# Opening of a three-layer graph kernel: who makes the first sums, shifts and score columns, and how much filler TensorE runs

## The chip, the cores and the metric

One Trainium2 chip, eight cores. Each core takes one of the eight graphs (a batch entry) and runs the same program on its own data; the cores share nothing but the chip's memory and power. The time is the device time of the slowest core, in microseconds (us). The engines are TensorE (PE: matmuls and transposes), VectorE (DVE), ScalarE (ACT), GpSimd (POOL) and SyncE (SP, which here only starts DMAs).

## The reference, cut to what matters

```python
x0 = layernorm(x)                                  # (1024, 256) for each core, no gain
for l in range(3):                                 # graph attention layers
    si, sj = x0 @ attn_w[l, :256], x0 @ attn_w[l, 256:]
    s = si[:, None] + sj[None, :] + attn_b[l]
    s = where(s >= 0, s, 0.2 * s)
    p = softmax(where(adj + eye > 0, s, -inf))     # 1024 x 1024
    h = layernorm(x0 + p @ x0) * g1 + beta1
    x0 = layernorm(h + gelu(h @ W1 + b1) @ W2 + b2) * g2 + beta2
x = x + x0
# then an expert stage on x: layernorm, a 256x256 product, a 256-1024-256 expert
# for each half of the rows, one more 256x256 product, gelu, and x is added
```

The dots si and sj of the first layer are not taken from the normalised x but from the raw one: with w a row of weights, dot(layernorm(x), w) = (dot(x, w) - mean * sum(w)) * rstd. So the sum of each weight row (`row_sum`), the mean and rstd of each row of x are needed beside the raw dots.

## The kernel before

The 1024 rows of a core's graph are eight tiles of 128 rows, in two halves of four (`UR = 4`): tiles 0 to 3 are the near half, 4 to 7 the far half. A stage A or B of a layer computes the attention sums of one half of the receiving rows over all eight tiles of sending rows. For each sending tile t: VectorE writes the 128x512 scores (`scores`, L613), the mask is subtracted (`mask` on GpSimd, L387; tiles 0 of A, 3 and 6 of B in the first layer on VectorE itself, L619), ScalarE takes the exponential (`exps`, L1059), and TensorE adds tile t's part into four banks (`aggregate`, L1382). Each engine works through its own instruction list, written out by hand, and semaphores tie the lists together. No planner reorders anything.

What comes ahead of the first exponential is the opening:

- SyncE starts the DMAs in this order: the two halves of x, the eight tiles of the adjacency matrix, the bias and norm rows (`rows_in`), the attention rows of the later layers (`later_rows_in`), weights. ScalarE starts three small ones: the first attention row, the identity, the attention bias.
- TensorE spreads the first attention row over 128 partitions into a bank; ScalarE copies it to `attn_row` (L1178).
- VectorE, per half, takes mean and variance of the rows (L836, L839) and the raw dots with the far weight (index 1, sj; `start_dots`, each a `reduce`, L529). In the first half it also sums the two weight rows (`row_sum`, L844) and makes the shift -mean * rstd for ScalarE (`start_shift`, L542). GpSimd makes rstd (`power`, L345 and L346). Then come sj of all eight tiles (`start_scores`), the second shift, the dots and si of the near half, and `columns(0, 0)`, which makes the 128x4 columns `s8`, `s2` (from sj) and `c8` (from si) of the near half (L549 to L551).
- ScalarE normalises x into X (`start_norm`, L1012: tiles 0 to 3, then 4 and 5), and turns the adjacency tiles into `nbr` as they land (`neighbours`, L1021). GpSimd clears the diagonal block of each (`own_edge`, L378). TensorE transposes each (`turn_neighbours`, L1312) and ScalarE copies the transposes to `nbr_t` (`neighbours_turned`, L1026). After the third and fourth transposition TensorE runs four products whose result nobody reads (`fill`, L1318).
- VectorE takes the masked maximum of sj over each half for receiving tiles 0 to 3 (`row_max`, L529, eight in all, in pairs of a half), from which `guard` makes G and H. TensorE broadcasts H and G as rows (`broadcast`, L1350), ScalarE copies H (`copy_h`, L1033), and the scores need both.
- Between `guard` and the first score VectorE takes the four near-weight dots of the far half, its si, and `columns(0, 1)`.

Then stage A runs. In it the four remaining adjacency tiles pass through the same steps: on ScalarE `neighbours(5)` and `neighbours(6)` stand ahead of the first exponential, `neighbours_turned(4)` and `neighbours(7)` between the first and the second, `neighbours_turned(5)` and the norms of tiles 6 and 7 between the second and the third, `neighbours_turned(6)` between the third and the fourth. TensorE turns one adjacency tile after each of the tiles 0, 1 and 2 of the sums, and waits for the exponential of each next one; after tile 4 it broadcasts for stage B. VectorE takes the row maxima of receiving tiles 4 to 7 between the scores, and after the last score of A it waits for the later rows and takes four dots with them (`score_rows(0)`), ahead of the first score of B.

## Time and profile before

| | us |
|---|---|
| median of 3 runs (range) | 334.36 (334.04 to 334.76) |
| the profiled execution, its own time | 334.37 |
| its span on the slowest core (core 6) | 332.6 |
| spans of the eight cores | 329.6 to 332.6 |
| PE busy on core 6 | 303.6 (91%) |
| DVE, ACT, POOL busy | 271.5 (82%), 232.7 (70%), 206.2 (62%) |

The span runs from the first to the last instruction of a core; the device time is 1.8 us longer. A row of a timeline gives the start, the length, the engine, the line of the kernel, the operation and, in brackets, how long the engine had been idle and what released it. Instructions of VectorE and ScalarE overlap their successors by some 0.08 us, so start-to-start distances are a little shorter than lengths. A 32-bit matmul of the sums shows as two records, so a tile of the sums (four matmuls) is x8. PEclk is the granted clock as a share of 2.4 GHz.

### The profile page before, as it was taken

Reading aid. Unit: us, or ns where it says so; the run is one execution under the profiler, and the core shown is the slowest. Engines: PE = TensorE matmul, PEld = TensorE weight load, DVE = VectorE, ACT = ScalarE, POOL = GpSimd, SP = SyncE. Lnnn points to the kernel's source line nnn. Section 1 sums busy time; section 2 is a strip of 40 time slices with the busy share of each in tenths; the row PEclk is TensorE's granted clock in tenths of the full one; section 3 lists DMA queues with packets and bytes.
Section 4 is the critical chain, followed back from the end, with each engine's and each line's share of the span. In section 5 each row is a group of like instructions: output and inputs, shape, how many; then the busy total and the mean of one; then the engine's idle time right before and its main releaser. Section 6 shows DMA issues by size and latency. Waiting matters only on the chain.

```text
span 332.6 us, 5473 instructions; the slowest of 8 cores (329.6 to 332.6 us)
## 1 busy us (share of the span) xinstructions
PE 303.6 (91%) x1819; PEld 212.9 (64%) x1822; DVE 271.5 (82%) x713; ACT 232.7 (70%) x407; POOL 206.2 (62%) x321
## 2 busy tenths in 40 slices
PE   2367999999999899999999989999999999999995
PEld 0346888568478677846847867784673775455484
DVE  3999798798999889779899988967998867948531
ACT  2797677894687586779368858678928665857842
POOL 1417496797957669757695766979989666600000
PEclk9996999999999999999999999999999999999999
DMA  6999900520110000024112003000520000000101
GB/s 192 254 293 191 314 19 2 175 79 0 63 66 0 0 3 0 1 65 144 48 63 65 1 0 101 28 1 2 164 90 0 1 2 1 2 0 0 63 2 63
DMA packets 11437, 21.28 MB, mean 64 GB/s; under 512 B 1425, under 2 KB 8081, under 8 KB 11282
## 3 DMA queue, kind: packets, MB, share of 16 engines
q1 hardware_dynamic: 11120, 20.88, 21.2%
q8 instruction: 14, 0.23, 0.3%
q10 hardware_dynamic: 290, 0.07, 0.1%
q14 instruction: 13, 0.11, 0.1%
HBM read 19.89 MB, written 1.05 MB: 63 GB/s over the span
## 4 chain that ended last, share of the span: by engine, by line
PE 43%; DVE 25%; POOL 13%; issue 8%; ACT 8%; DMA 1%; DVEq 0%; ACTq 0%
PE agg L1382 10%; PE agg L1422 6%; PE ff L1446 6%; PE work L1422 5%; PE ff L1498 5%; DVE junk L529 4%; DVE prob L613 4%; POOL rstd L346 4%; DVE prob L668 3%; PE ff L1382 2%; DVE w2s L677 2%; POOL var_e L345 2%; PE work L1477 2%; PE work L1498 2%; PE agg L1462 2%
## 5 line engine op out<-in xcount | busy, mean ns | idle before, releaser
L1382 PE MATMUL agg<-X,prob 128*128 128x257 f32 x288 | 68.8, 390 | 5.2 <-ACT prob L1059 5.2
L1446 PE MATMUL ff<-w2s,prob 128*128 128x256 f16 x576 | 64.6, 273 | 0.0
L1382 PEld LDWEIGHTS agg<-X,prob 128*128 128x128 f32 x288 | 54.1, 194 | 15.0 <-ACT prob L1059 7.9
L387 POOL TENSOR_TENSOR prob<-prob,nbr_t 128x512 f32<-128x512 f32 x43 | 51.4, 1216 | 18.6 <-DVE prob L613 18.5
L1446 PEld LDWEIGHTS ff<-w2s,prob 128*128 128x128 f16 x576 | 56.0, 98 | 7.6
L1422 PE MATMUL work<-inT,w1s 128*128 128x512 f16 x192 | 45.5, 379 | 1.5 <-DVE prob L668 0.8
L1422 PE MATMUL agg<-inT,w1s 128*128 128x512 f16 x192 | 45.3, 380 | 1.8 <-DVE prob L668 1.5
L1059 ACT ACTIVATE prob<-prob,s 128x512 f32<-128x512 f32 x48 | 33.5, 715 | 12.5 <-POOL prob L387 12.0
L1012 ACT ACTIVATE h<-h,shift,rstd 128x256 f32<-128x256 f32 x48 | 27.5, 595 | 18.6 <-POOL shift L363 14.0
L346 POOL TENSOR_TENSOR rstd<-var_e,neg_half 128x1 f32<-128x1 f32 (+1 forms) x58 | 35.3, 608 | 4.5
L345 POOL TENSOR_TENSOR var_e<-mv,eps_row 128x1 f32<-128x1 f32 (+1 forms) x58 | 15.4, 265 | 35.6 <-DVE mv L653 11.1
L1422 PEld LDWEIGHTS agg<-inT,w1s 128*128 128x128 f16 x192 | 18.0, 98 | 26.9 <-DVE prob L668 7.0
L1422 PEld LDWEIGHTS work<-inT,w1s 128*128 128x128 f16 x192 | 18.3, 98 | 24.0 <-DVE inT L664 2.1
L1103 ACT ACTIVATE work<-work,bias1s 128x512 f32<-128x512 f32 x32 | 21.3, 666 | 16.7 <-PE work L1422 16.1
L668 DVE TENSOR_TENSOR prob<-work,prob 128x512 f16<-128x512 f32 x32 | 21.8, 682 | 8.6 <-ACT prob L1109 8.6
L613 DVE SCALAR_TENSOR_TENSOR prob<-work,s,hT_rest 128x512 f32<-128x512 f32 x32 | 22.2, 740 | 3.9 <-PE work L1350 2.2
L529 DVE CUSTOM_DVE_ANT_0 junk<-h,attn_row 128x256 bf16<-128x256 f32 x48 | 24.6, 542 | 0.3
L1103 ACT ACTIVATE agg<-agg,bias1s 128x512 f32<-128x512 f32 x32 | 21.3, 665 | 4.9 <-PE agg L1422 3.7
L1382 PE MATMUL ff<-X,prob 128*128 128x257 f32 x96 | 22.7, 387 | 1.0 <-ACT prob L1059 0.9
L668 DVE TENSOR_TENSOR prob<-agg,prob 128x512 f16<-128x512 f32 x32 | 21.6, 679 | 2.3 <-ACT prob L1109 2.2
L404 POOL TENSOR_TENSOR X<-h,row_s 128x256 f32<-128x256 f32 x24 | 19.5, 814 | 5.4 <-ACT h L1012 5.4
L1382 PEld LDWEIGHTS ff<-X,prob 128*128 128x128 f32 x96 | 17.6, 189 | 5.5 <-ACT prob L1059 3.3
(171 smaller groups left out, 574.2 us busy)
## 6 DMA issues: line engine op xcount, KB each, us to landing
chunk<-in_w SPq DMA_DIRECT2D x20, 512.0 KB, 4.4
prob<-in_adj SPq DMA_DIRECT2D x8, 512.0 KB, 13.9
row_s<-in_rows SPq DMA_DIRECT2D x1, 1536.0 KB, 26.7
h<-in_x SPq DMA_DIRECT2D x2, 512.0 KB, 6.1
nbr<-in_x SPq DMA_DIRECT2D x2, 512.0 KB, 4.9
attn_row<-in_attn_rows SPq DMA_DIRECT2D x1, 512.0 KB, 26.8
out<-nbr_t SPq DMA_DIRECT2D x2, 256.0 KB, 2.1
out<-nbr_t SPq DMA_DIRECT2D x4, 128.0 KB, 1.9
```

The lines of the kernel that those rows point to most:

```text
L346: pool.tensor_tensor(rstd[:, which, a:b], var_e[:, which, a:b], neg_half[:, a:b], ALU.pow)\
L387: pool.tensor_tensor(prob[:, 1 - half, t], prob[:, 1 - half, t], nbr_t[:, t, half * U:(half + 1) * U], ALU.subtract)\
L529: junk_steps[slot] = step(dve.tensor_tensor_reduce(junk[:, slot, 0:n], in0, in1, 1.0, start, op0, op1, accum))
L613: dve.scalar_tensor_tensor(prob[:, 1 - half, t], bank[:, 0:U], s8[:, t:t + 1], H_row[:, half], ALU.add, ALU.max)\
L668: dve.tensor_tensor(hid[:, k, 1], hid_bank(u, k)[:, 0:U], hid[:, k, 0], ALU.subtract).then_inc(hid_low, 1)
L1012: act.activation(dst, src, ACT.Identity, scale=rstd[:, which, t:t + 1], bias=shift[:, which, t:t + 1])\
L1059: act.activation(prob[:, 1 - u % HALVES, t], prob[:, 1 - u % HALVES, t], ACT.Exp, bias=s2[:, t:t + 1])\
L1103: act.activation(bank, bank, ACT.Gelu, bias=bias1s[:, stage, k:k + 1], scale=1.0 / (W_SCALE * IN_SCALE)).then_inc(gelu_done, 1)
L1382: ins = pe.matmul(sum_bank[half][r][:, 0:D + 1], prob[:, 1 - half, t, r * P:(r + 1) * P], X[:, t, :], start=(t == 0 or bool(near) and t == ...
L1422: ins = pe.matmul(hid_bank(u, k)[:, 0:U], w1s[:, slot, i, d, k * P:(k + 1) * P], inT[:, half, j, d], start=(d == 0 and i + j == 0), stop=( ...
L1446: ins = pe.matmul(ff[r % 2][:, 0:D], hid[:, k, i, r * P:(r + 1) * P], w2s[:, slot, j, k], start=(k == 0 and i + j == 0), stop=(k == KH - 1 ...
L1498: ins = pe.matmul(y_bank[i][d][:, 0:b - a], w2s[:, slot, j, k, d * P:(d + 1) * P], hid[:, k, i_hid, a:b], start=(k == 0 and i_hid + j == 0 ...
```

## The change

- ScalarE copies the first attention row in two parts, far weight first, and each copy sums its part into `row_sum`; VectorE's sum goes away. VectorE and TensorE wait for both parts.
- The two first shifts go from VectorE to GpSimd, as two small operations each (a product and a multiplication by -1), behind the rstd of the same half.
- `columns` of the first layer is split: `start_rise(half)` makes `c8` of a half, `start_columns` makes `s8` and `s2` of all eight tiles at once, between the far dots and the first score.
- Of the four near-weight dots of the far half three stay ahead of the first score; the fourth, si of that half and its `c8` stand behind the second score.
- The eight first row maxima take another order: the fourth adjacency tile's come last for both halves.
- On GpSimd the diagonal block of adjacency tile 6 is cleared behind the mask of tile 1, not ahead of the mask loop; that of tile 7 stays behind the mask of tile 2.
- On ScalarE `neighbours(6)` stands behind the first exponential, and the norms of tiles 6 and 7 behind the third with its `neighbours_turned(6)`, ahead of the fourth.
- TensorE runs seven filling products after the fourth transposition instead of four, and seven more, into a bank that the sums later start anew, ahead of the first tile of the sums.

```diff
@@ -363,6 +363,12 @@
                 pool.tensor_scalar(shift[:, 1, t:t + 1], mv[:, 1, t, 0:1], rstd[:, 1, t:t + 1], -1.0, ALU.mult, ALU.mult)\
                     .then_inc(shift_ready[1], 1)
 
+            def start_shift(half):
+                a, b = half * UR, (half + 1) * UR
+                pool.wait_ge(rstd_ready[START], half + 1)
+                step(pool.tensor_tensor(shift[:, 0, a:b], mv[:, 0, a:b, 0], rstd[:, 0, a:b], ALU.mult))
+                pool.tensor_scalar(shift[:, 0, a:b], shift[:, 0, a:b], -1.0, 0.0, ALU.mult, ALU.add).then_inc(shift_ready[START], 1)
+
             def front_power(kind, r):
                 power(kind, r, r + 1, r + 1)
 
@@ -435,11 +441,13 @@
             pool.memset(eps_row[:], EPS).then_inc(norm_consts, 1)
             pool.wait_ge(norm_consts, 2)
             power(START, 0, UR, 1)
+            start_shift(0)
             pool.wait_ge(ident_in, 16)
             pool.tensor_copy(ident16[:], ident[:]).then_inc(ident_ready, 1)
             step(pool.tensor_scalar(off_diag[:], ident[:], -1.0, 1.0, ALU.mult, ALU.add))
             power(START, UR, NT, 2)
-            for it in range(NT - 1):
+            start_shift(1)
+            for it in range(NT - 2):
                 own_edge(it)
             for l in range(L):
                 A, B = HALVES * l, HALVES * l + 1
@@ -447,8 +455,8 @@
                     mask(A, t)
                     if l and t == UR:
                         affine(A - 1, UR - 1)
-                    if l == 0 and t == 2:
-                        own_edge(NT - 1)
+                    if l == 0 and t in (1, 2):
+                        own_edge(NT - 3 + t)
                 for t in range(NT):
                     mask(B, t)
                 if l:
@@ -811,9 +819,17 @@
                 for t in range(a, b):
                     reduce(x_raw[:, t], attn_row[:, 0, w], ALU.mult, ALU.add, 0.0, s_raw[:, t, w:w + 1])
 
-            def start_shift(half):
-                dve.wait_ge(rstd_ready[START], half + 1)
-                make_shift(START, half * UR, (half + 1) * UR)
+            def start_rise(half):
+
+                a, b = half * UR, (half + 1) * UR
+                dve.scalar_tensor_tensor(c8[:, a:b], s_ij[:, a:b, 0], attn_bias[:, 0:1], rise_row[:, a:b], ALU.add, ALU.mult)\
+                    .then_inc(cols_ready, 1)
+
+            def start_columns():
+
+                dve.wait_ge(s_ready, NT)
+                step(dve.scalar_tensor_tensor(s8[:], s_ij[:, :, 1], 1.0 - SLOPE, zero_row[:], ALU.mult, ALU.add))
+                need(step(dve.scalar_tensor_tensor(s2[:], s_ij[:, :, 1], SLOPE, zero_row[:], ALU.mult, ALU.add)))
 
             def start_scores(w, a, b):
 
@@ -839,34 +855,29 @@
                     ins = dve.bn_aggr(mv[:, 0, t], stats[:, 0, t])
                 ins.then_inc(var_ready[START], 1)
                 if half == 0:
-                    dve.wait_ge(attn_row_ready, 1)
-
-                    step(dve.tensor_reduce(row_sum[:, 0:1], attn_row[:, 0:1], mybir.AxisListType.X, ALU.add))
+                    dve.wait_ge(attn_row_ready, 2)
                 start_dots(1, half * UR, (half + 1) * UR)
-                if half == 0:
-                    start_shift(0)
 
             start_scores(1, 0, NT).then_inc(s_ready, NT)
-            start_shift(1)
             start_dots(0, 0, UR)
             need(step(start_scores(0, 0, UR)))
 
             dve.wait_ge(bias_in, 16)
-            columns(0, 0)
+            start_rise(0)
             for l in range(L):
                 A, B = HALVES * l, HALVES * l + 1
                 chunks = iter(range(*splits(l)))
                 if l == 0:
-                    for it in range(0, UR, 2):
-                        for half in range(HALVES):
-                            row_max(l, half, it)
-                            row_max(l, half, it + 1)
+                    for half, it in ((0, 0), (0, 1), (1, 0), (0, 2), (1, 1), (1, 2), (0, 3), (1, 3)):
+                        row_max(l, half, it)
                     guard(A)
-                    start_dots(0, UR, NT)
-                    need(step(start_scores(0, UR, NT)))
-                    columns(0, 1)
+                    start_dots(0, UR, NT - 1)
+                    start_columns()
                     scores(A, 0)
                     scores(A, 1)
+                    start_dots(0, NT - 1, NT)
+                    need(step(start_scores(0, UR, NT)))
+                    start_rise(1)
                     for t in range(2, NT):
                         scores(A, t)
                         if t < UR + 2:
@@ -1175,7 +1186,9 @@
             act.wait_ge(far_set, 2)
             table(ACT.Exp)
             act.wait_ge(first_row_spread, 1)
-            act.activation(attn_row[:, 0].rearrange("p w d -> p (w d)"), h_bank[:, 0:2 * D], ACT.Copy).then_inc(attn_row_ready, 1)
+            for w in (1, 0):
+                act.activation(attn_row[:, 0, w], h_bank[:, w * D:(w + 1) * D], ACT.Copy, accum_out=row_sum[:, 0, w:w + 1])\
+                    .then_inc(attn_row_ready, 1)
             for t in range(UR):
                 start_norm(t)
             for it in range(UR):
@@ -1194,12 +1207,13 @@
                 copy_h(A)
                 if l == 0:
                     neighbours(UR + 1)
-                    neighbours(UR + 2)
                 else:
                     for r in range(UR - 1):
                         move_near(l, r)
                 for t in range(UR if l else 0, NT):
                     exps(A, t)
+                    if l == 0 and t == 0:
+                        neighbours(UR + 2)
                     if l and t == UR:
                         move_near(l, UR - 1)
                     if l and UR < t:
@@ -1210,7 +1224,7 @@
                         neighbours_turned(UR + t)
                     if l == 0 and t == 0:
                         neighbours(UR + 3)
-                    if l == 0 and t == 1:
+                    if l == 0 and t == 2:
                         start_norm(UR + 2)
                         start_norm(UR + 3)
                 for t in range(NT):
@@ -1312,10 +1326,10 @@
                     ins = pe.transpose(bank[:, t * P:(t + 1) * P], tile_cols(nbr[:, it], t), ident16[:])
                 ins.then_inc(nbrt_done, 1)
 
-            def fill(count):
+            def fill(count, bank=g_bank[0]):
 
                 for i in range(count):
-                    pe.matmul(g_bank[0][:, 0:U], ident16[:], nbr[:, i % 2, 0:U], start=True, stop=True)
+                    pe.matmul(bank[:, 0:U], ident16[:], nbr[:, i % 2, 0:U], start=True, stop=True)
 
             def s_rows(l, half, a=0, b=UR):
 
@@ -1338,7 +1352,7 @@
                 pe.wait_ge(guard_ready, u + 1)
                 if u == 0:
 
-                    pe.wait_ge(attn_row_ready, 1)
+                    pe.wait_ge(attn_row_ready, 2)
                 if half:
 
                     pe.wait_ge(h_copied, u)
@@ -1539,13 +1553,15 @@
             for it in range(UR):
                 turn_neighbours(it)
                 if it >= 2:
-                    fill(4)
+                    fill(4 if it == 2 else 7)
             for l in range(L):
                 A, B = HALVES * l, HALVES * l + 1
                 if l == 0:
                     broadcast(A)
                     turn_neighbours(UR)
                     s_rows_again(0)
+                    pe.wait_ge(nbrt_ready, 2)
+                    fill(7, agg[1])
                 for t in range(NT):
                     for r in range(UR):
                         aggregate(A, r, t)
```

## Rows read from the trace of the kernel before

**Rows 1.** All cores: span and mean granted clock of TensorE, slowest core 6.
```profile
core 0: 329.6 us, clock 1.000
core 1: 332.5 us, clock 0.995
core 2: 331.1 us, clock 1.000
...
core 4: 331.1 us, clock 1.000
core 5: 331.0 us, clock 1.000
core 6: 332.6 us, clock 0.990
```

**Rows 2.** Timeline, TensorE, core 6: start, length, line, out<-in, xcount, [idle before <-releaser].
```profile
17.18 1.03 PE L1318 MATMUL ff<-nbr,ident 128*128 128x512 bf16 x4
...
22.04 0.65 PE L1350 MATMUL ff<-ident,H 128*128 128x128 f32 x4 [2.17 <-DVE H L581]
...
26.71 3.68 PE L1382 MATMUL agg<-X,prob 128*128 128x257 f32 x8 [1.92 <-ACT prob L1059]
...
35.82 3.89 PE L1382 MATMUL agg<-X,prob 128*128 128x257 f32 x16
...
45.62 0.60 PE L1382 MATMUL ff<-X,prob 128*128 128x257 f32 x2
```

**Rows 3.** Windows, core 6: PE, PEld, DVE, ACT, POOL busy, then PEclk.
```profile
24.00:26.00 2.00, 0.79 (x4) 0.39 (x2) 1.86 (x7) 1.46 (x3) 1.01 (x2) 0.50 1.03 165
```

**Rows 4.** Timeline, TensorE, core 2, whose clock stayed up.
```profile
26.98 2.00 PE L1382 MATMUL agg<-X,prob 128*128 128x257 f32 x8 [2.72 <-ACT prob L1059]
...
29.54 2.00 PE L1382 MATMUL agg<-X,prob 128*128 128x257 f32 x8
...
34.41 3.89 PE L1382 MATMUL agg<-X,prob 128*128 128x257 f32 x16
...
44.22 2.12 PE L1382 MATMUL ff<-X,prob 128*128 128x257 f32 x9
```

**Rows 5.** Timeline, VectorE, core 6, 7 to 26 us.
```profile
7.41 0.65 DVE L844 TENSOR_REDUCE row_sum<-attn_row 128x2 f32<-128x512 f32 x1
...
9.45 0.23 DVE L542 SCALAR_TENSOR_TENSOR shift<-mv,rstd 128x4 f32<-128x4 f32 x1
...
15.81 0.16 DVE L549 SCALAR_TENSOR_TENSOR s<-s_ij,zero_row 128x4 f32<-128x4 f32 x1
...
22.24 0.42 DVE L529 CUSTOM_DVE_ANT_0 junk<-h,attn_row 128x256 bf16<-128x256 f32 x1
...
22.59 0.64 DVE L529 CUSTOM_DVE_ANT_0 junk<-h,attn_row 128x256 bf16<-128x256 f32 x1
...
24.36 0.74 DVE L613 SCALAR_TENSOR_TENSOR prob<-ff,s,hT_rest 128x512 f32<-128x512 f32 x1
25.21 0.69 DVE L619 TENSOR_TENSOR prob<-prob,nbr_t 128x512 f32<-128x512 f32 x1
```

**Rows 6.** Timeline, ScalarE, core 6, 5 to 30 us.
```profile
5.81 0.60 ACT L1178 ACTIVATE attn_row<-ff 128x512 f32<-128x512 f32 x1 [2.18 <-PE ff L1534]
...
21.08 1.16 ACT L1021 ACTIVATE nbr<-prob,far_col 128x1024 bf16<-128x1024 int32 x1
...
23.22 2.18 ACT L1021 ACTIVATE nbr<-prob,far_col 128x1024 bf16<-128x1024 int32 x2
25.93 0.72 ACT L1059 ACTIVATE prob<-prob,s 128x512 f32<-128x512 f32 x1 [0.54 <-DVE prob L619]
...
28.51 0.71 ACT L1059 ACTIVATE prob<-prob,s 128x512 f32<-128x512 f32 x1
```

**Rows 7.** Timeline, ScalarE, core 2, 30 to 34 us.
```profile
30.38 1.08 ACT L1012 ACTIVATE X<-h,shift,rstd 128x256 f32<-128x256 f32 x2
...
32.95 0.71 ACT L1059 ACTIVATE prob<-prob,s 128x512 f32<-128x512 f32 x1
```

**Rows 8.** Timeline, VectorE, core 4: where the later rows arrive.
```profile
37.83 0.43 DVE L529 CUSTOM_DVE_ANT_0 junk<-row_s,attn_row 128x256 bf16<-128x256 f32 x1 [3.05 <-issue]
```

**Rows 9.** Timeline, TensorE, core 4, 49 us.
```profile
49.34 2.00 PE L1382 MATMUL ff<-X,prob 128*128 128x257 f32 x8 [0.17 <-ACT prob L1059]
```

**Rows 10.** Tile act_junk, core 6: engine, op, xcount, ns min/median/max, first and last start.
```profile
L1070 ACT ACTIVATE act_junk<-h x8: 398/417/418, 100.1 to 189.7; 128x256 bf16<-128x256 f32 x8
L1070 ACT ACTIVATION_READ_ACCUMULATOR act_junk<-h x8: 186/187/187, 100.4 to 190.0; 128x1 f32 x8
```

**Rows 11.** Timeline, GpSimd, core 6, 7 to 9 us.
```profile
7.64 0.20 POOL L345 TENSOR_TENSOR var_e<-mv,eps_row 128x4 f32<-128x4 f32 x1 [6.78 <-DVE mv L839]
```

**Rows 12.** Timeline, TensorE, core 1, 27 us.
```profile
27.10 3.39 PE L1382 MATMUL agg<-X,prob 128*128 128x257 f32 x8 [2.57 <-ACT prob L1059]
```

## The prediction, on record before the result

> **What bounds the kernel now.** I read the spans of all cores first. The time is that of the slowest core, and the cores fall in two kinds: cores 1 and 6 end at 332.5 and 332.6 us and are the only ones whose mean clock is below 1; the others end at 331.1 or earlier, cores 2 and 4 at 331.1 [rows 1]. The busy shares say that TensorE bounds the whole (91%), and the chain of waits, read next, shows where the change can act: up to 26.7 us it is VectorE's opening, from there on almost unbroken TensorE. So what counts is when TensorE starts its sums and whether it then runs without a stop.
>
> The timeline of TensorE on core 6 shows three things [rows 2]. The first tile of sums starts at 26.71 and takes 3.68 us. The fourth and fifth start at 35.82, and stage B starts at 45.62. The windows say why the first is slow: the granted clock is 0.50, that is 1.2 GHz, in 24 to 26 us [rows 3]; before it fell TensorE had sat idle 2.17 us ahead of the broadcast at 22.04 and it sat idle 1.92 us more ahead of the sums [rows 2]. On core 2, at 2.4 GHz, a tile takes 2.00 us, the fourth starts at 34.41 and stage B at 44.22 [rows 4]. Span less start of stage B is 332.6 - 45.62 = 287.0 on core 6 and 331.1 - 44.22 = 286.9 on core 2: all that follows costs the same, and a core's span is the start of its stage B plus 287.0.
>
> Then VectorE and ScalarE of the opening [rows 5, 6], since TensorE waits for an exponential, and ScalarE of core 2 [rows 7], to see what holds the second to fourth tiles when the clock is up: one ScalarE instruction stands behind another there. Core 4 has a bound of its own. Its VectorE sat 3.05 us until the later rows arrived at 37.83 [rows 8], its stage B then ran at ScalarE's pace, and TensorE still waited for an exponential at 49.34 [rows 9].
>
> **VectorE's path to H, core 6** [rows 5]. An instruction costs its length less an overlap of 0.08. Removed: the sum of the weight row 0.65 - 0.08 = 0.57; the first shift 0.23 - 0.08 = 0.15; the second about 0.08; and two of the three small columns at 15.81, about 0.2 together. Sum 1.0 us. Against it, the last row maximum now starts from the result of the one just ahead of it, so the overlap is lost: 0.15 at most. Net 0.85. H, which released TensorE at 22.04 [rows 2], comes at 21.15 or so.
>
> What could spoil that: the two summing copies. A 128x256 copy with a sum is 0.42 plus a read of 0.19 [rows 10], less an overlap of 0.08 or so: 0.54 each, 1.1 for both instead of one copy of 0.6. The one copy began at 5.81 [rows 6], so both parts are there at 6.9, before VectorE reaches the dots at 7.41. Cost nothing with 0.5 to spare; without that cover 0.5. The shifts on GpSimd stand behind its rstd; two 128x4 operations are unmeasured as such, and I bound them by 0.3 us (a shift on VectorE is 0.23 [rows 5]) and 1.2 us for a pair. I take 0.6: the 128x4 addition at 7.64 takes 0.20 [rows 11], and there are two with a wait between. VectorE made the first shift only at 9.45, behind its dots, though rstd was ready half a microsecond earlier, so ScalarE's first norm moves by -0.1 to +0.5; behind it stand adjacency tiles that wait for DMA, which hide it. The identity and the second rstd stand behind the shift on GpSimd and have idle time ahead of them. Cost nothing.
>
> **From H to the first exponential** the gain doesn't stay whole, for ScalarE copies H behind `neighbours(4)`, which ends at 21.08 + 1.16 = 22.24 [rows 6]. H is copied from 22.2 to 22.8 instead of from 22.7. VectorE has by then its three dots and the two wide columns: 21.15 + 3 x 0.34 + 0.2 + 0.3 = 22.7. The first score starts at 22.85 instead of 24.36, the exponential at 22.85 + 0.85 + 0.7 = 24.4 instead of 25.93 [rows 5, 6]: 1.5 us earlier, TensorE ready to start at 25.2.
>
> The three dots still stand beside GpSimd's `own_edge`: the dot at 22.59 took 0.64 where its neighbour at 22.24 took 0.42 [rows 5]; 0.2 is in the line above. By the Trainium skill (GPSIMD Engine Reference, section 1, Specifications) GpSimd shares its memory interfaces with VectorE and contends with VectorE instructions that read two operands from SBUF, as the dots do; the trace agrees with 0.22 us. Were every one of the three slowed so, the first score would start 0.25 later and nothing behind it would change.
>
> **Fillers.** Four take 1.03 [rows 2], so three more 0.78 us, ending at 20.9, ahead of H. The seven ahead of the sums take 1.8. They start at 23.85, behind the turn of adjacency tile 4 and the repeated rows, and end at 25.65: 0.45 us later than the exponential would let the sums start. That is hidden, as the next step shows. With them TensorE's longest pause from 19 us on falls from 2.17 to about 1 us, and I expect the clock to stay at 2.4 GHz on all cores, as it did on core 2 with a pause of 2.72 us [rows 4]; core 1 fell after one of 2.57 [rows 1, 12]. That is the step that I am least sure of.
>
> **The second to fourth tile: ScalarE holds them.** Between the first exponential and the second, ScalarE now has `neighbours(6)` too, 2.18 / 2 = 1.08 [rows 6]. Second exponential: 24.4 + (28.51 - 25.93) + 1.08 = 28.1, instead of 28.51. So of 1.5 us only 0.4 is left at the second tile, TensorE pauses 1 us and starts it at 28.9. It runs 1.85, turns tile 6 (0.45), and at 31.2 finds the third exponential done. ScalarE copies the turned tile at 31.4 (0.9), then does the two norms (1.0; before they stood earlier, [rows 7]), then the fourth exponential, 33.3 to 34.0. The fourth tile starts at 34.05. On core 2 the same count gives 34.05 too, 0.35 earlier than 34.41 [rows 4]; on core 6 it is 1.75 earlier than 35.82 [rows 2], and 1.4 of that is the clock. From there to stage B core 2 took 44.22 - 34.41 = 9.81, all TensorE.
>
> **Sum.** Core 6: 34.05 + 9.81 + 287.0 = 330.9. Core 2: 330.7. Core 1, whose sums began 0.4 later than core 6's, at 27.10 [rows 12], 331.2. Core 4: the rows' arrival and ScalarE's pace behind it are not touched, so 331.1 stays. Core 0 stands for the early ones (329.6 [rows 1]): there ScalarE copies H as soon as its list allows already, so the first score gains about 0.6 only, and with `neighbours(6)` and the norms ahead of the fourth exponential the fourth tile comes up to 0.8 later: 330.4. Core 5 (331.0) is of core 2's kind with ScalarE 0.2 later: no gain, 331.0. The slowest is then at 331.2, 1.4 under 332.6. The profiled execution took 334.37, 1.8 more than its span and equal to the median of the runs: 333.0 us.
>
> **Rivals.**
> (a) Full gain: ScalarE isn't the holder in the second to fourth tile, and the rows happen to come early on all cores. Then 1.5 stays everywhere, the slowest is near core 1's 332.5 - 1.5 - 1.4 = 329.6, and core 2's kind 329.6: 331.4. For it: ScalarE has 0.5 us idle ahead of the first exponential [rows 6]. Against: its list behind that is full, and core 4 waited 3.05 [rows 8].
> (b) The clock falls all the same on one core, in the pause of 1 us before the second tile or behind it. Part of the 1.4 is lost: span 332.2 to 332.6, time 334.2, no change. For it: pauses remain; core 6 fell after a pause of 2.17, core 2 did not after 2.72 [rows 2, 4], so the pause alone does not tell.
> (c) The other side: the clock falls before the new seven fillers, as it did on core 6, because the three added ones don't prevent it. At 1.2 GHz the seven take 3.6 us (twice 1.8; a tile of sums took 3.68 against 2.00 [rows 2, 4]). They begin at 24.3 behind slow transposes, end at 27.9, and push the first tile past its old start of 26.71 by 1.2 us. The clock comes back about 30, so the second tile starts at 31.25, and with ScalarE's norms now ahead of the fourth exponential that tile starts at 36.4 to 36.8 instead of 35.82: 335.0 to 335.4. It decides from the point where the clock is down ahead of 24 us on any core.
> (d) The change shifts only what DMA decides: if a core gets its later rows after 37.83, it ends above 331.1 whatever the opening does; 1 us later is 332.1, time 333.9. This is a tail of my forecast.
>
> **Chances.** Forecast 0.66 (own range 332.4 to 333.9), (a) 0.12, (b) 0.15, (c) 0.07. A change of 0.2% is 0.67 us, about what a measurement here can tell. Faster: 0.62 of the forecast (the rest of it is (d)'s tail) and 0.12 of (a) and 0.02 of (b), 0.76. Within 0.2%: 0.18. Slower: 0.06. The range 331.6 to 334.5 leaves out part of (a) and all of (c).
>
> **What would show it.** The row maxima start 0.8 to 1.1 earlier; the first score starts right behind ScalarE's copy of H; no window of any core below clock 1 between 20 and 34 us; the second exponential only 0.4 earlier on a core like 2 and ScalarE without idle ahead of it; the fourth exponential behind the norms, TensorE waiting 0.5 for it; spans of the cores within 1 us of each other near 331. Wrong would be: a core still at 0.5 clock, a first tile at 3.7 us, or the slowest core under 330.

## The result: slower by 0.3%, and the profile after

The kernel after takes 335.42 us in the median of 15 runs, the kernel before 334.59 us in 15 runs beside it. The ratio is 1.0029, 95% interval 1.0018 to 1.0039. I had forecast 333.0 us and a range of 331.6 to 334.5, with a chance of 0.06 for slower by more than 0.2%. The profiled execution took 336.16 us. The ratios leave out disturbed runs, and the experiments h1 to h4 fell on a chip that granted all cores a lower clock, so that only their first 50 us and their ends are read here.

All cores of after, span and mean clock:

```profile
core 0: 333.5 us, clock 1.000
core 1: 331.9 us, clock 1.000
core 2: 332.7 us, clock 1.000
...
core 6: 334.4 us, clock 0.999
core 7: 331.8 us, clock 1.000
```

Against [rows 1] the clock is up everywhere: core 1 gained 0.6, but core 2 lost 1.6, and core 6 lost 1.8 although its clock no longer fell. The window that stood at 0.50 in [rows 3] (core 6; PE, PEld, DVE, ACT, POOL busy, then the granted clock) is now:

```profile
24.00:26.00 2.00, 2.00 (x23) 1.74 (x21) 0.71 (x1) 1.66 (x3) 0.48 (x1) 1.00 1.09 208
```

So the clock did what was forecast, and something else costs more than it gives. TensorE on core 2, timeline, against [rows 4]:

```profile
25.88 2.00 PE L1396 MATMUL agg<-X,prob 128*128 128x257 f32 x8
29.48 2.00 PE L1396 MATMUL agg<-X,prob 128*128 128x257 f32 x8 [0.95 <-ACT prob L1070]
...
34.63 3.73 PE L1396 MATMUL agg<-X,prob 128*128 128x257 f32 x16 [0.47 <-ACT prob L1070]
...
44.28 3.79 PE L1396 MATMUL ff<-X,prob 128*128 128x257 f32 x16
48.23 2.00 PE L1396 MATMUL ff<-X,prob 128*128 128x257 f32 x8 [0.17 <-ACT prob L1070]
```

The first tile starts 1.10 earlier, the second only 0.06, behind a wait of 0.95 (forecast: 1), the fourth behind one of 0.47 (forecast: 0.5). Stage B starts at 44.28 against 44.22, as good as unchanged. But span less that start is 332.7 - 44.28 = 288.4, where both cores of before gave 287.0 and 286.9. The sum's fixed term is not fixed. The waits of 0.17 in stage B, which before only core 4 showed [rows 9], are now on every core: TensorE has caught up with the scores.

VectorE on core 2, the kernel before, from its block of small operations to the first score, and its first score of stage B (`prob<-work`):

```profile
23.77 0.08 DVE L529 DVE_READ_ACCUMULATOR2_ANT s_raw<- 128x1 f32 x1
23.88 0.22 DVE L821 SCALAR_TENSOR_TENSOR s_mid<-mv,row_sum,s_raw 128x4 f32<-128x4 f32 x1
24.14 0.16 DVE L824 SCALAR_TENSOR_TENSOR s_ij<-s_mid,rstd 128x4 f32<-128x4 f32 x1
...
24.62 0.75 DVE L613 SCALAR_TENSOR_TENSOR prob<-ff,s,hT_rest 128x512 f32<-128x512 f32 x1
...
39.58 0.75 DVE L613 SCALAR_TENSOR_TENSOR prob<-work,s,hT_rest 128x512 f32<-128x512 f32 x1
```

The same in the kernel after:

```profile
23.53 0.75 DVE L621 SCALAR_TENSOR_TENSOR prob<-ff,s,hT_rest 128x512 f32<-128x512 f32 x1 [1.11 <-ACT hT_rest L1044]
24.38 0.69 DVE L627 TENSOR_TENSOR prob<-prob,nbr_t 128x512 f32<-128x512 f32 x1
24.99 0.75 DVE L621 SCALAR_TENSOR_TENSOR prob<-ff,s,hT_rest 128x512 f32<-128x512 f32 x1
25.65 0.42 DVE L537 CUSTOM_DVE_ANT_0 junk<-h,attn_row 128x256 bf16<-128x256 f32 x1
25.99 0.09 DVE L537 DVE_READ_ACCUMULATOR2_ANT s_raw<- 128x1 f32 x1
26.11 1.00 DVE L837 SCALAR_TENSOR_TENSOR s_mid<-mv,row_sum,s_raw 128x4 f32<-128x4 f32 x1
27.15 0.35 DVE L840 SCALAR_TENSOR_TENSOR s_ij<-s_mid,rstd 128x4 f32<-128x4 f32 x1
27.53 0.22 DVE L825 SCALAR_TENSOR_TENSOR c<-s_ij,attn_bias,rise_row 128x4 f32<-128x4 f32 x1
27.67 0.74 DVE L621 SCALAR_TENSOR_TENSOR prob<-ff,s,hT_rest 128x512 f32<-128x512 f32 x1
...
40.52 0.75 DVE L621 SCALAR_TENSOR_TENSOR prob<-work,s,hT_rest 128x512 f32<-128x512 f32 x1
```

The first score starts 1.09 earlier, right behind ScalarE's copy of H as forecast. The first score of B starts 0.94 later. Between the two stood 14.96 us, now 16.99. Dot, two additions and column behind the second score take 25.65 to 27.67, 2.02 us, and `s_mid`, 128x4, takes 1.00 where it took 0.22. GpSimd on core 2 beside it:

```profile
25.88 1.21 POOL L393 TENSOR_TENSOR prob<-prob,nbr_t 128x512 f32<-128x512 f32 x1 [0.47 <-DVE prob L621]
27.05 0.48 POOL L384 TENSOR_TENSOR nbr<-nbr,off_diag 128x128 bf16<-128x128 bf16 x1
```

The mask runs 25.88 to 27.09, and `s_mid`, begun at 26.11, ends at 27.11; `own_edge` runs to 27.53, and `s_ij` ends at 27.50. Each small operation ends when GpSimd's does.

This is the ledger, as means over the eight cores of the two profiled executions, from the same rows of each core. TensorE's last products take 1.89 us in both and stand in no line of it.

| term | before | after | change |
|---|---|---|---|
| start of A's first score on VectorE | 23.72 | 22.96 | -0.76 |
| from there to B's first score (the stretch) | 15.58 | 17.02 | +1.44 |
| from there to the start of TensorE's last products | 286.39 | 286.65 | +0.26 |
| end of these to the end of the span (the tail) | 3.35 | 3.93 | +0.58 |
| mean span | 330.9 | 332.5 | +1.5 |

The third term lies in 286.30 to 286.54 on the cores of before, although their B began anywhere from 37.69 to 40.97. That is the fixed term, and it starts at VectorE's first score of B. Its growth in after is one row of VectorE, here core 2's, found on all cores and on none of before:

```profile
50.23 0.17 DVE L648 RECIPROCAL rden<-agg 128x1 f32<-128x1 f32 x1 [0.25 <-issue]
```

For the fourth term the queues of the page differ by one row, 13 packets of instruction fetch before and 14 after:

```profile
q14 instruction: 14, 0.11, 0.1%
```

The page counts what falls within the span. The fourteenth is no extra packet: before has it too, but there on core 2 it starts at 332.4, 1.3 us behind the end of the span; after has it at 330.6, 2.1 us ahead of the end, while the last output is written.

The slowest core has bad luck on top. On core 6 an adjacency tile arrived at 18.31 (ScalarE, timeline):

```profile
18.31 1.15 ACT L1032 ACTIVATE nbr<-prob,far_col 128x1024 bf16<-128x1024 int32 x1 [2.07 <-DMA prob<-in_adj]
```

Its first score then started at 25.29, B's at 42.27: 16.98 behind, as on most of the others. Arrivals differ so from run to run. The ruler for the experiments is therefore, beside the time, the span averaged over all cores and runs of a kernel (uncertain by 0.05 to 0.13): after 332.32; before 331.32, 331.42 and 331.57 in the three sets of the experiments.

### The profile page after: what moved, and what is told of

It is laid out like the page before. It is cut to its first block, busy times and chain, and to the rows that moved or that the text cites. A ratio compares the mean times of both kernels' runs of the same rounds, so it can differ in the third digit from the quotient of the medians.

```text
span 334.4 us, 5495 instructions; the slowest of 8 cores (330.6 to 334.4 us)
## 1 busy us (share of the span) xinstructions
PE 307.4 (92%) x1829; PEld 213.3 (64%) x1832; DVE 272.1 (81%) x708; ACT 233.1 (70%) x410; POOL 206.9 (62%) x325
## 3 DMA queue, kind: packets, MB, share of 16 engines
HBM read 19.89 MB, written 1.05 MB: 63 GB/s over the span
## 4 chain that ended last, share of the span: by engine, by line
PE 42%; DVE 23%; POOL 13%; ACT 8%; issue 7%; DMA 5%; SPq 1%; DVEq 0%; ACTq 0%; POOLq 0%
PE ff L1460 9%; PE agg L1436 6%; PE agg L1396 6%; PE work L1436 6%; DVE prob L621 5%; PE ff L1512 5%; DMA prob<-in_adj 5%; POOL rstd L346 4%; DVE junk L537 3%; DVE prob L676 3%; DVE w2s L685 2%; POOL var_e L345 2%; PE work L1491 2%; PE agg L1476 2%; PE work L1512 2%
## 5 line engine op out<-in xcount | busy, mean ns | idle before, releaser
L1396 PE MATMUL agg<-X,prob 128*128 128x257 f32 x288 | 67.0, 383 | 4.6 <-ACT prob L1070 4.6
L1396 PEld LDWEIGHTS agg<-X,prob 128*128 128x128 f32 x288 | 53.1, 190 | 13.9 <-ACT prob L1070 7.2
L1396 PE MATMUL ff<-X,prob 128*128 128x257 f32 x96 | 23.4, 390 | 1.3 <-ACT prob L1070 1.2
```

Source lines behind the costliest of these rows:

```text
L1396: ins = pe.matmul(sum_bank[half][r][:, 0:D + 1], prob[:, 1 - half, t, r * P:(r + 1) * P], X[:, t, :], start=(t == 0 or bool(near) and t == ...
```

## The experiments

Each row was run beside the kernel before; "mean span" is less that of before in its set, "low clock" how many of the 8 cores in the average run had a mean clock under 0.997 (before: 4.1 to 4.5).

| kernel | time us | ratio, 95% interval | mean span | low clock |
|---|---|---|---|---|
| e1 block ahead again | 334.52 | 1.0003 (0.9993 to 1.0013) | +0.63 | 0.2 |
| e2 old ScalarE and GpSimd order | 335.49 | 1.0028 (1.0016 to 1.0040) | +1.00 | 0.3 |
| e3 both | 334.17 | 0.9983 (0.9970 to 0.9996) | -0.26 | 0.3 |
| e4 old fillers | 335.35 | 1.0019 (1.0010 to 1.0028) | +0.91 | 3.1 |
| f1 block behind first score | 334.91 | 1.0004 (0.9992 to 1.0016) | +0.30 | 0.2 |
| f2 before + fillers only | 333.98 | 0.9977 (0.9964 to 0.9991) | -0.69 | 0.4 |
| f3 after, later dots moved | 334.47 | 0.9995 (0.9982 to 1.0007) | -0.02 | 0.2 |
| f4 e3 + later dots moved | 333.71 | 0.9969 (0.9957 to 0.9980) | -0.60 | 0.2 |
| i1 f2 + later dots moved | 334.21 | 0.9974 (0.9964 to 0.9984) | -0.83 | 0.4 |
| i2 i1 + whole opening | 334.24 | 0.9983 (0.9971 to 0.9996) | -0.58 | 0.5 |
| i3 i1 + GpSimd's shifts only | 333.72 | 0.9971 (0.9960 to 0.9982) | -0.92 | 0.3 |

**e1, the block alone.**

```diff
-                    start_dots(0, UR, NT - 1)
+                    start_dots(0, UR, NT)
+                    need(step(start_scores(0, UR, NT)))
                     start_columns()
+                    start_rise(1)
                     scores(A, 0)
                     scores(A, 1)
-                    start_dots(0, NT - 1, NT)
-                    need(step(start_scores(0, UR, NT)))
-                    start_rise(1)
```

> The kernel after, with the moved block (the last far dot, the two additions of the start scores, the second rise column) put back ahead of the first score; all else as after. Theory 1, the block on VectorE's path: between the first score of stage A and the first score of stage B VectorE spent 14.96 us before and 17.0 us after, because the block costs 1.05 us of list and its small additions stand beside GpSimd's mask (0.99 us for one that took 0.22). Put back, the stretch falls to about 15.0 us, the first score comes about 1 us later, and stage B's first score about 1 us earlier than after (mean 39.0 against 39.99 us), unless copy_h(B) or the later rows come last; span about 1 us less than after: 334.3 us, ratio to before 0.998 to 1.001. Theory 2, ScalarE's new order is what delays: nothing changes, 335.4 us, ratio 1.003. Theory 3, the filling products delay: 335.4 us as well.

Measured: 334.52 us, `s_mid` 0.22 on every core. Theory 1 holds for the time, theories 2 and 3 alone are out. But the mean span fell by 0.4 where I had expected 1, and the stretch only from 17.0 to 16.0 to 16.3, not to 15.0, since B's first score now waits, on all cores (VectorE, core 2):

```profile
39.27 0.75 DVE L621 SCALAR_TENSOR_TENSOR prob<-work,s,hT_rest 128x512 f32<-128x512 f32 x1 [0.93 <-ACT hT_rest L1043]
```

ScalarE's copy of B's H stood ready to take over. It waits in turn for TensorE, which broadcasts this H only behind the fifth tile of A, and the fourth tile waits for ScalarE (TensorE, then ScalarE, core 2):

```profile
34.38 3.73 PE L1395 MATMUL agg<-X,prob 128*128 128x257 f32 x16 [0.47 <-ACT prob L1069]
37.95 0.60 PE L1363 MATMUL ff<-ident,H 128*128 128x128 f32 x4
...
38.59 0.60 ACT L1043 ACTIVATE hT_rest<-ff 128x512 f32<-128x512 f32 x1 [1.52 <-PE ff L1363]
```

**e2 and e3, the orders of ScalarE and GpSimd.** e2 is this; e3 is e1 and e2 together.

```diff
-            for it in range(NT - 2):
+            for it in range(NT - 1):
                 own_edge(it)
...
-                    if l == 0 and t in (1, 2):
-                        own_edge(NT - 3 + t)
+                    if l == 0 and t == 2:
+                        own_edge(NT - 1)
...
                     neighbours(UR + 1)
+                    neighbours(UR + 2)
...
-                    if l == 0 and t == 0:
-                        neighbours(UR + 2)
...
-                    if l == 0 and t == 2:
+                    if l == 0 and t == 1:
                         start_norm(UR + 2)
```

> The kernel after, with ScalarE's list and GpSimd's list of masked tiles in the order of before (neighbours(6) ahead of the first exp, the norms behind the second exp, own_edge(6) up front); the block stays behind the second score. Theory 1: TensorE starts stage B earlier (17.3 to 17.7 us behind its first tile against 18.4) but stage B's first score stays where VectorE's list puts it, at 40.0 us in the mean, and the time is unchanged at 335.4 us, ratio 1.002 to 1.004. Theory 2, ScalarE's order holds TensorE and so all that follows: 0.7 to 1.1 us less, 334.4 us, ratio 0.999 to 1.001.

> The kernel after, with both undone (block ahead of the first score, ScalarE's and GpSimd's orders of before): what is left of the change are ScalarE's sums of the first attention row, GpSimd's first shifts, the order of the maxima and the filling products. Theory 1: as with the block alone, about 334.3 us, ratio 0.998 to 1.001. Theory 2 with theory 1: the opening's saving of 1.1 to 1.5 us comes through to stage B, 333.5 us, ratio 0.996 to 0.998. Theory 3, the filling products delay: no better than 335 us.

Measured: e2 changes nothing (335.49 us, stretch 16.9 to 17.1). On top of e1 the same edit gives 0.9 of mean span: e1 +0.63, e3 -0.26. So theory 2 is true and invisible: the two orders cost 0.9 us, but as long as the block holds VectorE longer still it can't be measured. They were undone together; that it is ScalarE's is read from the waits. From A's first score to TensorE's broadcast of B's H there are 14.84 us in e1 and 13.64 in e3 (mean of eight cores), and the copy of B's H follows it (ScalarE of e3, core 2):

```profile
37.19 0.60 ACT L1043 ACTIVATE hT_rest<-ff 128x512 f32<-128x512 f32 x1 [0.85 <-PE ff L1362]
```

e3 came out at 334.17 where I had expected 333.5. Its stretch is 14.95 to 15.5 on seven cores, but 17.64 on core 7, whose VectorE waited for the later rows (first of the four later dots, as [rows 8]):

```profile
38.70 0.43 DVE L537 CUSTOM_DVE_ANT_0 junk<-row_s,attn_row 128x256 bf16<-128x256 f32 x1 [3.86 <-issue]
```

The third holder in line is a DMA, my rival (d).

**e4, the old fillers.**

```diff
-                    fill(4 if it == 2 else 7)
+                    fill(4)
...
-                    pe.wait_ge(nbrt_ready, 2)
-                    fill(7, agg[1])
```

> The kernel after, with the filling products of before (four behind the third and fourth turned tile, none behind the second half of the start scores). Theory 1 with the clock as forecast: on cores whose opening is late the granted clock falls again in 20 to 36 us (mean clock of such a core 0.98 to 0.99), and where copy_h(B) then comes behind VectorE's list stage B starts later; with VectorE's list 2 us longer there is room, so the time is 335.4 to 336.0 us, ratio 1.003 to 1.005. Theory 3, the filling products delay the first scores or are worth nothing: 335.0 us or less.

Measured: 335.35 us, as after, and the clock falls again on 3.1 cores of 8. The window of core 0 shows it (columns as above), and yet core 0 is the earliest of all with 330.7 us:

```profile
24.00:26.00 2.00, 2.00 (x7) 1.55 (x6) 1.93 (x5) 2.00 (x3) 1.18 (x2) 0.50 1.02 311
```

With VectorE's list as the holder a slow TensorE costs nothing: what the fillers bring was lost too. The fillers delay nothing either (theory 3 is out).

**f1, the block out of the mask's way.**

```diff
                     scores(A, 0)
-                    scores(A, 1)
                     start_dots(0, NT - 1, NT)
                     need(step(start_scores(0, UR, NT)))
                     start_rise(1)
+                    scores(A, 1)
```

> The kernel after, with the moved block one place earlier: behind the first score of stage A instead of behind the second, so that it ends before GpSimd has its first score to mask; the instructions of VectorE are the same in number and kind. If GpSimd's mask beside it is what stretches the block: the addition s_mid takes 0.22 us instead of 0.99, the block 1.05 instead of 2.0, and the stretch from VectorE's first score of A to its first of B falls from 16.98 to 16.0 us, unless copy_h(B) comes last as it did at 16.0 to 16.3 in e1; mean span over cores and runs 0.4 to 0.9 us under the 332.3 of after, time 334.5 to 335.0 us. If the additions are slow for another reason (the dot's accumulator just ahead of them, the semaphore between them): 0.99 us stays, time 335.4 us.

Measured: VectorE, core 2:

```profile
24.45 0.65 DVE L537 CUSTOM_DVE_ANT_0 junk<-h,attn_row 128x256 bf16<-128x256 f32 x1
25.03 0.08 DVE L537 DVE_READ_ACCUMULATOR2_ANT s_raw<- 128x1 f32 x1
25.14 0.22 DVE L837 SCALAR_TENSOR_TENSOR s_mid<-mv,row_sum,s_raw 128x4 f32<-128x4 f32 x1
25.40 0.17 DVE L840 SCALAR_TENSOR_TENSOR s_ij<-s_mid,rstd 128x4 f32<-128x4 f32 x1
```

`s_mid` is back to 0.22, the block takes 24.45 to 25.74 = 1.29 us (the dot, 0.65, now stands beside an `own_edge`), the stretch 16.26 and the time 334.91. The same instructions one place earlier give back 0.6 of mean span. Ahead of the first score, in before, they took 23.42 to 24.62 with the two columns from sj (0.15) among them, 1.05 us without these. So of the block's 2.0 us about 1.05 is list and 0.95 is standing beside GpSimd.

**f2, the fillers alone on the kernel before.**

```diff
-                    fill(4)
+                    fill(4 if it == 2 else 7)
...
                     s_rows_again(0)
+                    pe.wait_ge(nbrt_ready, 2)
+                    fill(7, agg[1])
```

> The kernel before with the filling products of after and nothing else (seven behind the fourth turned tile, seven more into a free bank behind the second half of the start scores). The granted clock stays up (before: 4 of 8 cores below 0.997 in the average run; expected under 1), copy_h(B) no longer comes last on late cores (1.2 to 1.5 us of wait on cores 1 and 6 before), VectorE's stretch from A's first to B's first score is 14.96 us on every core that the later rows don't hold. By my forecast's first step the slowest core gains 1.2 us: 333.2 to 333.6 us, ratio 0.995 to 0.998, mean span 0.3 to 0.7 us under 331.3. If the clock is worth nothing because the later rows' arrival holds the slowest cores anyway: 334.2 to 334.5 us. VectorE's list is that of before, so the wait of 0.25 us ahead of a reciprocal of stage A that after shows, and the output's tail of 3.8 us (before 3.35), are absent if they belong to the changed lists of the other engines.

Measured: 333.98 us, ratio 0.9977. Cores with a low clock fall from 4.2 to 0.4 in the average run. This is the part of the change that is worth its place, 0.7 us. The reciprocal's wait is absent and the tail is 3.28 to 3.36, so both costs belong to the other parts. The fillers are not a cure on every core: in the profiled run cores 1 and 5 still fell (mean clock 0.994; core 1 to 0.50 in 24 to 26 us) and ended at 331.8 and 331.5, the others with clock 0.999 or more at 331.1 or less.

**f3 and f4, the later rows' dots out of the way.** In f3 on the kernel after, in f4 on e3. `later_dots(i)` holds the two dots of layer i that were in `score_rows(0)`, and for the last layer the addition behind them:

```diff
-                    score_rows(0)
...
                 for r in range(UR):
                     first_shift(A, r)
+                    if l == 0 and r == 1:
+                        later_dots(1)
+                    if l == 0 and r == 2:
+                        later_dots(2)
```

The shifts belong to stage A's rows, but VectorE makes them behind its last score of stage B; the dots leave the list ahead of B's first score and do not stand in stage A, as the expectation of h1 below has it.

> The kernel after, with the four dots and the addition for the later layers' rows (1.9 us, up to 2.9 beside a mask) taken from in front of stage B's first score and put behind the first shifts of stage A's second and third row. Theory 1 in its wider form: whatever stands on VectorE's list ahead of B's first score delays all that follows, until copy_h(B) comes last. B's first score then starts 0.1 us behind the end of copy_h(B), some 15.9 to 16.1 us behind A's first score instead of 16.98; time 334.3 to 334.8 us, mean span 0.5 to 1.0 us less than after. Rival: the dots cost the same where they now stand (VectorE has no slack there either): 335.2 us or more.

> e3 (block ahead of the first score, orders of ScalarE and GpSimd as before) with the four dots moved as in f3. In e3 VectorE waited 1.5 to 3.9 us for the later rows and then did the dots (1.7 us) before B's first score, 15.2 to 17.6 us behind A's first. With the dots away, B's first score starts behind copy_h(B), 14.9 to 15.1 us behind A's first score on every core, and the late arrival of the later rows no longer sets the slowest core: mean span 0.4 to 0.8 us under e3's 331.06, time 333.2 to 333.7 us, ratio to before 0.996 to 0.998. Rival, the dots are only moved to another place of the path: 334.2 us, as e3.

Measured: f3 334.47 us, the stretch 16.0 on every core, mean span 0.9 us less than after: other instructions than those of the change, taken from the same stretch of VectorE's list, bring as much and more. f4 333.71 us, the stretch 14.83 to 15.11 on all eight cores, whatever the rows do. Its mean span is 0.24 under e3's (0.34 when each is set against before in its set), where I had expected 0.4 at the least; the time fell by 0.5, in the range. The wait of 0.25 us of after did not go away. It stands ahead of the first moved dot (VectorE of f3, core 2):

```profile
49.82 0.43 DVE L537 CUSTOM_DVE_ANT_0 junk<-row_s,attn_row 128x256 bf16<-128x256 f32 x1 [0.23 <-issue]
```

**h1 to h4 and i1 to i3, where the opening's saving goes.** h1 is f2 with the four dots moved; h2 is f2 with the opening of after (ScalarE's sums and GpSimd's shifts, no other part); h3 is h2 with the dots moved; h4 is h1 with this part of it alone:

```diff
-            act.activation(attn_row[:, 0].rearrange("p w d -> p (w d)"), h_bank[:, 0:2 * D], ACT.Copy).then_inc(attn_row_ready, 1)
+            for w in (1, 0):
+                act.activation(attn_row[:, 0, w], h_bank[:, w * D:(w + 1) * D], ACT.Copy, accum_out=row_sum[:, 0, w:w + 1])
```

i1 is h1 and i2 is h3 again; i3 is i1 with `start_shift` on GpSimd alone.

> The kernel before with the filling products (f2) and the four dots of the later rows moved into stage A (as f3). VectorE's, ScalarE's and GpSimd's lists are else those of before. B's first score follows the end of copy_h(B) on every core, 14.9 to 15.1 us behind A's first, whatever the later rows' arrival: mean span 0.2 to 0.5 us under f2's 330.73, time 333.4 to 333.8 us. The output's tail stays at 3.3 us and is not 3.8, if the longer tail of all kernels with the changed opening comes from their longer lists on ScalarE or GpSimd. Rival: nothing is gained over f2, 334.0 us, as the dots cost the same in stage A.

> The kernel before with the filling products (f2) and the opening of after: ScalarE sums the first attention row, GpSimd makes the first shifts; the columns, the maxima's order, the block and ScalarE's order as before. VectorE loses about 1 us of its list ahead of the first score, so A's first score starts 0.5 to 1.0 us earlier than in f2 for the same arrival of the adjacency, but the later rows then hold B's first score as in e3: mean span 0.2 us under to 0.3 over f2's 330.73, time 333.7 to 334.2 us. The tail shows whether ScalarE's or GpSimd's list is what brings the fourteenth packet of instruction fetch into the last output: 3.8 us and 14 packets if so, 3.3 us and 13 if it was the order of VectorE's list.

> h2 with the four dots moved (h1 and h2 together). If the later rows are what swallowed the opening's saving, it now comes through: mean span 0.4 to 0.9 us under that of h2, 333.0 to 333.5 us. If the saving is lost elsewhere (ScalarE's list, copy_h(B)): as h1 or h2, 333.7 us.

> h1 with ScalarE's sums of the first attention row, the shifts staying on VectorE: h3 without GpSimd's part. The fourteenth packet of instruction fetch and the tail of 3.8 us are there if it is ScalarE's list that brings them, 13 packets and 3.3 us if it is GpSimd's. A's first score about 0.5 us earlier than in h1; time 333.1 to 333.6 us.

Measured, in the traces: h1 has 13 fetch packets and tails of 3.27 to 3.42 us; h4, three ScalarE instructions longer, has 14 and 3.58 to 4.04. h2 and h3 have 14 and 3.48 to 4.50. In h2 the stretch reaches 16.62 on core 0, in h3 it is 14.83 to 15.05 everywhere.

> The kernel of h1 (before, filling products, the four dots moved) on another chip, where the clock is up. As expected of h1: mean span 0.2 to 0.5 us under f2's 330.73, time 333.4 to 333.8 us; if the dots cost the same in stage A, 334.0 us.

> The kernel of h3 (h1 with ScalarE's sums and GpSimd's first shifts). A's first score starts 0.3 to 0.8 us earlier than in i1, B's first still 14.85 to 15.05 us behind it, and the tail is 3.6 to 4.2 us against 3.3. If the opening's saving reaches the end less only the tail: mean span 0 to 0.3 us under i1. If the saving is eaten elsewhere too: 0.3 to 0.5 us over i1.

> h1 with GpSimd's first shifts alone; ScalarE copies the first attention row in one instruction and VectorE sums it, as before. ScalarE's list has 407 instructions as before, so instruction fetch shows 13 packets and the tail is 3.3 us. The shifts take some 0.3 us from VectorE's list ahead of the first score: mean span 0.1 to 0.4 us under i1's, time 333.2 to 333.6 us. If GpSimd's list (325 instead of 321) also brings a fourteenth packet, the tail is 3.8 and the time that of i1 or 0.2 over it.

Measured: i1 334.21, i2 334.24, i3 333.72 us. i1 is no better than f2 by more than the uncertainty, which was h1's rival and not what I had expected. B's first score no longer waits for rows, and the stretch is 0.32 shorter than in f2 (14.84 against 15.16 in the mean), but the part behind it is 0.18 longer (286.62 against 286.44): the dots took about half of it back in their new place. i2 starts A's first score 0.6 earlier in the mean (23.47 against 24.05) and pays 0.6 in the tail (3.90 against 3.32); its mean span is 0.25 over i1's. i3 has GpSimd's four instructions more, 13 packets, tails of 3.27 to 3.36, and the lowest mean span of all, though within the uncertainty of i1's.

VectorE of i1, core 2, shows a trap of such lines: the releaser named is TensorE, but ScalarE's copy (second fence, ScalarE) ends at 37.59, 0.08 ahead of the score:

```profile
37.67 0.75 DVE L613 SCALAR_TENSOR_TENSOR prob<-work,s,hT_rest 128x512 f32<-128x512 f32 x1 [2.93 <-PE work L1355]
```

```profile
36.99 0.60 ACT L1038 ACTIVATE hT_rest<-ff 128x512 f32<-128x512 f32 x1 [0.84 <-PE ff L1355]
```

## Why the prediction was wrong, step by step

**"A core's span is the start of its stage B plus 287.0": the step that failed.** On cores 2 and 6 of before, B's first score on VectorE (39.58, 40.87) and TensorE's start of B (44.22, 45.62) lie 4.6 and 4.75 apart, so either would do as anchor, and I took TensorE's, as the busiest engine. After, core 2's TensorE is where it was and its span is 1.6 longer: VectorE is what holds. Its first score of B came 0.7 us later in the mean, not earlier. Behind B's first score the stretch is 286.3 to 286.9 in every profiled run at full clock, but for three single cores (287.3, 287.8, 288.4). Stage B's rows carried the sign: TensorE waits for exponentials at 49.34 on core 4 [rows 9], that is, for scores. I had read that as a bound of core 4 alone. All eight cores of before would have shown it: span less TensorE's start of B is 286.8 to 288.6, with core 4 the far one, and span less VectorE's first score of B is 291.5 to 291.9.

**The moved block has no term in the sum.** I costed what leaves VectorE ahead of the first score (0.85 to 1.0) and stopped there. That the same dot, additions and column come back behind the second score, on the engine that held B, stands nowhere: 1.0 us of list, 1.0 beside the mask. The row of a dot at 0.64 beside `own_edge` [rows 5] was used for three dots and not for the block. The trace of before held the price beside a mask as well: one of the four later dots took 1.36 where the last two took 0.41, with two masks beside it (VectorE and GpSimd, core 2):

```profile
37.38 1.36 DVE L529 CUSTOM_DVE_ANT_0 junk<-row_s,attn_row 128x256 bf16<-128x256 f32 x1
...
36.01 2.45 POOL L387 TENSOR_TENSOR prob<-prob,nbr_t 128x512 f32<-128x512 f32 x2 [1.46 <-DVE prob L613]
```

Nor did the move win much ahead of the first score: there VectorE of after stands idle for 1.1 to 1.7 us on four of the eight cores until H is copied (1.11 on core 2), so there the block of 1.05 us could have stood in that wait. The Trainium skill (SBUF — State Buffer, section "SBUF: two separate sides") says that the port pair of the two engines is an exclusive lock: of a VectorE operation with two SBUF inputs and a GpSimd operation that reads SBUF the one that starts first has it for its whole length, and the other blocks. The trace agrees to 0.02 us: `s_mid` ends at 27.11, the mask at 27.09. By that rule a mask of 1.2 us just ahead of a block of small operations was to be priced at up to one mask, not at the 0.22 that I gave a dot.

**The opening: right in kind, half in size.** The first score starts behind the copy of H as forecast, by 1.09 us earlier on core 2 and 0.76 in the mean, where I had 1.5 for core 6. There the adjacency's late tile made it 0.93 later. What I missed is what goes with three more ScalarE instructions 320 us later: a fetch packet beside the last output, and 0.6 us of tail.

**ScalarE holds the second to fourth tile: right, but hidden behind the block.** Waits of 0.95 and 0.47 against 1 and 0.5; the fourth tile at 34.63 where I had 34.05. In e3 against e1 the orders cost 0.9 us: the late tiles put off TensorE's broadcast of B's H, with it ScalarE's copy, and so B's first score. The sum had carried the late tiles to TensorE's start of B instead.

**The clock: right.** No core of the profiled execution fell, and in all runs the cores with a low clock went from about 4 of 8 to 0.4. Its worth is 0.7 us by f2, where my sum had put 1.4 on core 6; by e4 it is nothing while VectorE holds B.

**Core 4 at 331.1, held by the later rows:** 331.9. Its stretch of 16.97 is that of the other cores: the block held it, not the rows.

**The rivals.** (c), my slower side, did not occur: no core fell ahead of the fillers. The slowdown had a mechanism that I had not listed. (d) was real, but third in line, behind the block and behind ScalarE: it shows on core 7 of e3.

## What to carry to other kernels

Before a sum is anchored on one engine's start of a stage, subtract every candidate's start from the span on all cores: the one with the smallest scatter is the anchor (here 0.4 us among the eight cores of before for VectorE's first score of B, 1.8 for TensorE's start). An operation that is moved behind another still stands on its engine's list; price its new place, with what runs beside it, as carefully as its old one. Where several holders stand within 1 us of each other, undoing one shows little or nothing (e2 nothing, e1 part, e3 all): undo them together and apart, and let an average over cores and runs measure it, since the slowest core alone follows the arrivals of that run.

## What I had not expected of the hardware

- A 128x4 VectorE operation with its inputs in SBUF took 1.00 us instead of 0.22, to the end of a GpSimd mask of 128x512 that had begun 0.23 us before it; a place 0.7 us of list earlier it took 0.22 (f1).
- With 410 instead of 407 instructions on ScalarE's list the last packet of instruction fetch comes beside the last output, and no longer behind the end of the span, on all 96 cores of twelve profiled kernels against none of 40 in the other five. With it goes a tail of 3.47 to 4.56 us instead of 3.27 to 3.50. Four more instructions on GpSimd or ten on TensorE do not bring it (i3, f2). That the packet itself makes the tail longer is argued from their going together, not shown.
- The wait of 0.25 is in after, e1 to e4, f1, f3 and f4, each time ahead of the 143rd operation of VectorE (semaphore instructions not counted), whether that is the reciprocal or a moved dot; it is absent in before and all others. The eight have the split columns and the new order of the maxima, the others have not (h2 differs from e3 by these alone). What in them brings it was not tried and stays open; so does why time less slowest span is 1.8 us for before and 2.1 for f2 and i1, which takes 0.3 us of their gain.
